# A software pipeline over graphs: second buffer for x3N, tick loop in pairs of ticks, and a new stage order

**Trace summary.** One profiled execution on the slowest core, in us unless ns is written; L12 is line 12 of the kernel. 1 busy time (PEld: TensorE's weight loads), 2 busy tenths in 40 slices (PEclk: granted clock), 3 DMA queues, 4 the chain that ended last, 5 costly groups with the idle time before them and its releaser, 6 DMA issues.

```text
span 1043.6 us, 17071 instructions
## 1 busy us (share of the span) xinstructions
PE 964.0 (92%) x5206; PEld 794.6 (76%) x5206; DVE 856.7 (82%) x2706; ACT 708.4 (68%) x1367; POOL 100.6 (10%) x100
## 2 busy tenths in 40 slices
PE   4999999999999999999987889999999999998772
PEld 3888888888888888888864578888888888887652
DVE  5788888888888888888887659888888999986653
ACT  3666666666666666666654658888888888886544
POOL 0000000000000000000001011111222222222100
PEclk9999999999999999999998999999999999999986
DMA  8000010000000000000000000000000000000000
GB/s 327 1 0 0 0 31 11 0 1 0 20 21 0 0 0 20 31 1 0 0 0 21 11 11 11 22 20 20 20 20 20 20 20 20 20 10 11 11 10 21
DMA packets 8525, 20.42 MB, mean 20 GB/s; under 512 B 944, under 2 KB 944, under 8 KB 7984
## 3 DMA queue, kind: packets, MB, share of 16 engines
q1 hardware_dynamic: 8496, 20.06, 5.2%
HBM read 11.67 MB, written 4.19 MB: 15 GB/s over the span
## 4 chain that ended last, share of the span: by engine, by line
PE 58%; issue 16%; ACT 13%; DVE 9%; POOL 3%; DMA 1%; ACTq 0%; POOLq 0%; DVEq 0%; SPq 0%
PE bank L327 7%; PE bank L328 7%; PE bank L330 7%; PE bank L359 5%; PE bank L361 5%; PE bank L360 5%; PE bank L335 4%; PE bank L320 3%; PE bank L322 3%; PE bank L321 3%; ACT edge L692 3%; ACT scaled L685 2%; DVE x2N L837 1%; PE bank L416 1%; PE bank L535 1%
## 5 line engine op out<-in xcount | busy, mean ns | idle before, releaser
L327 PE MATMUL bank<-adjT_hi,hN 128*128 128x512 f32 x384 | 157.9, 411 | 11.1 <-DVE adjT_lo L724 11.1
L328 PE MATMUL bank<-adjT_lo,hN 128*128 128x512 f32 x384 | 151.2, 394 | 0.0
L1081 POOL TENSOR_TENSOR rstd<-var_eps,minus_half 128x4 f32<-128x4 f32 x64 | 66.7, 1042 | 777.4 <-DVE var_eps L815 777.4
L577 ACT ACTIVATE work<-bank,bias_r 128x512 f32<-128x512 f32 x80 | 55.2, 690 | 108.2 <-PE bank L361 108.2
L330 PE MATMUL bank<-adjT_hi,hN 128*128 128x512 f32 x384 | 103.1, 390 | 0.0
L327 PEld LDWEIGHTS bank<-adjT_hi,hN 128*128 128x128 f32 x384 | 73.2, 191 | 29.5 <-issue 14.7
L328 PEld LDWEIGHTS bank<-adjT_lo,hN 128*128 128x128 f32 x384 | 73.1, 190 | 18.7 <-issue 3.9
L548 ACT ACTIVATE mT_hi<-bank 128x512 fp32r<-128x512 f32 x80 | 47.9, 599 | 57.0 <-PE bank L330 57.0
L330 PEld LDWEIGHTS bank<-adjT_hi,hN 128*128 128x128 f32 x384 | 72.4, 188 | 15.2
L535 PEld LDWEIGHTS bank<-yN,edge 128*128 128x128 f32 x512 | 63.0, 204 | 27.4 <-ACT yN L698 27.4
L535 PE MATMUL bank<-yN,edge 128*128 128x128 f32 x512 | 66.0, 291 | 15.4 <-ACT yN L698 15.0
(11 more groups left out here) (170 smaller groups left out, 2434.6 us busy)
## 6 DMA issues: line engine op xcount, KB each, us to landing
state<-x_tr SPq DMA_DIRECT2D x16, 256.0 KB, 2.7
x1N<-x_all SPq DMA_DIRECT2D x16, 256.0 KB, 2.3
out<-x_all SPq DMA_DIRECT2D x16, 256.0 KB, 2.0
x_all<-x_nat SPq DMA_DIRECT2D x3, 1024.0 KB, 14.9
adjT<-adj_tr SPq DMA_DIRECT2D x2, 512.0 KB, 5.7
edge<-adj_nat SPq DMA_DIRECT2D x1, 1024.0 KB, 11.1
x_all<-x_nat SPq DMA_DIRECT2D x1, 768.0 KB, 8.8
work<-temp_pack SPq DMA_DIRECT2D x1, 512.0 KB, 9.1
```

The costliest lines, as they stand in the source:

```text
L327: mm(psum, xN_hi[:, j, :], aT_hi[:, j, :], start=(j == 0), stop=False)
L328: mm(psum, xN_hi[:, j, :], aT_lo[:, j, :], start=False, stop=False)
L1081: nc.gpsimd.tensor_tensor(rstd[i][:, :], var_eps[i][:, :], minus_half[:, :], ALU.pow).then_inc(rstd_ready[i], 1)
```

**Old kernel.**

- median of 3 runs: 1047.35 us (1047.34 to 1050.47)
- profiled execution: 1045.44 us, span 1043.6 us
- busy over the span: PE, PEld: 964.0 us (92%), 794.6 us (76%)
- busy: DVE, ACT, POOL: 856.7 us (82%), 708.4 us (68%), 100.6 us (10%)
- mean granted clock of TensorE: 0.977
- chain that ended last, by engine: PE 58%, issue 16%, ACT 13%, DVE 9%, POOL 3%

**Computes.**

```python
x = _layernorm(x + L0(x, adj, ...))   # gated recurrent unit over the graph, 5 steps
# L1, attention over neighbours
h = x @ W
e = leaky_relu((h @ a_src)[:, :, None] + (h @ a_dst)[:, None, :], 0.2)
attn = softmax(where(adj + eye == 0, -1e9, e), axis=-1)
x = _layernorm(x + elu(attn @ h))
# L2, powers of the adjacency (1 to 3, for two equal adjacencies) and the input itself
x1 = adj @ x;  x2 = adj @ x1;  x3 = adj @ x2
x = _layernorm(x + sum_k(x_all[k] @ weight[k]))
# L3, pairwise scores, normalised over all pairs of a graph
e = (x @ a_i)[:, :, None] + (x @ a_j)[:, None, :]
e = (e - mean(e)) * rsqrt(var(e) + 1e-14) * adj + adj
alpha = softmax(where(e >= 0, e, 0.2 * e), axis=1)
x = _layernorm(x + sigmoid(alpha @ x))
```

**Patch.** Two tiles of `work`, free in the second part, hold x3N for two graphs in turn. The loop runs two ticks per iteration, so that the choice of tile is fixed in the code. Waits for the last reader of a reused buffer are written out. The lists of all four engines are rewritten: stages at the end of a tick are partly written at the head of the next, with a lag one higher, and some change places.

```diff
--- before.py
+++ after.py
@@ -104,7 +104,8 @@
         ex, rl, x2pre = wide("ex", [NT, D]), wide("rl", [NT, D]), wide("x2pre", [NT, D])
         x2T, uT, gN = wide("x2T", [N]), wide("uT", [N]), wide("gN", [NT, D])
         x2N, x3pre = wide("x2N", [NT, D]), wide("x3pre", [NT, D])
-        x3N, x3T, scaled = wide("x3N", [NT, D]), wide("x3T", [N]), wide("scaled", [2, N])
+        x3T, scaled = wide("x3T", [N]), wide("scaled", [2, N])
+        x3N = [work[:, i].rearrange("p (t d) -> p t d", t=NT) for i in (8, 9)]
         yN, sgN, x4pre = wide("yN", [NT, D]), wide("sgN", [NT, D]), wide("x4pre", [NT, D])
 
 
@@ -245,22 +246,31 @@
             group_steps(GROUPS - 1, final=True)
 
         LAG = 4
+        turn = [0]
+
+        def of_graph(pair):
+
+            return pair[turn[0]]
 
         def ticks(eng, order):
 
 
 
-            def tick(t):
+            def tick(t, odd):
                 for stage, lag, *args in order:
                     b = t - lag
                     if not isinstance(b, int) or 0 <= b < B:
+                        turn[0] = (odd + lag) % 2
                         stage(b, *args)
-            for t in range(LAG + 1):
-                tick(t)
-            with eng.Fori(LAG + 1, B, 1) as t:
-                tick(t)
-            for t in range(B, B + LAG):
-                tick(t)
+            deepest = max(lag for stage, lag, *args in order)
+            first = deepest + 3 + (B - deepest - 3) % 2
+            for t in range(first):
+                tick(t, t % 2)
+            with eng.Fori(first, B, 2) as t:
+                tick(t, first % 2)
+                tick(t + 1, (first + 1) % 2)
+            for t in range(B, B + deepest):
+                tick(t, t % 2)
 
         block = ctx.enter_context(nc.Block())
 
@@ -486,6 +496,7 @@
 
                 wait(pe, x2_copied, b + 1)
                 wait(pe, u_copied, b + 1)
+                wait(pe, x3pre_ready, b)
                 for t in range(NT):
                     psum = (B2, B0)[t // 2][:, (t % 2) * 2 * D:(t % 2 + 1) * 2 * D]
                     mm(psum, x2T[:, t * P:(t + 1) * P], w_x, start=(t % 2 == 0), stop=False,
@@ -510,7 +521,7 @@
 
             def x3_turn(b):
                 wait(pe, norm_done[2], b + 1)
-                transposes(B1, flat_(x3N)).then_inc(x3_turned, 1)
+                transposes(B1, flat_(of_graph(x3N))).then_inc(x3_turned, 1)
 
             def pair_mixed(b):
 
@@ -536,10 +547,10 @@
                                   start=(j == 0), stop=(j == NT - 1))
                 last.then_inc(gathered_ready, 1)
 
-            ticks(pe, ((twice, 3), (x1_turn, 0), (attend, 1, 0), (near_row, 0), (gather, 4), (attend, 1, 1),
-                  (attend, 1, 2), (attend, 1, 3), (x2_turn, 2), (x3_turn, 3), (project, 0),
-                  (adj_square, 0), (pair_mixed, 3), (once, 2), (pair_sums, 3), (pair_row, 3),
-                  (prob_turns, 0), (weigh, 2), (prob_turn_2, 0), (prob_turn_3, 0)))
+            ticks(pe, ((adj_square, 1), (prob_turns, 1), (weigh, 3), (prob_turn_2, 1), (prob_turn_3, 1),
+                   (twice, 3), (x1_turn, 0), (attend, 1, 0), (near_row, 0), (gather, 4),
+                   (x2_turn, 2), (project, 0), (attend, 1, 1), (attend, 1, 2), (x3_turn, 3),
+                   (attend, 1, 3), (pair_mixed, 3), (pair_row, 3), (pair_sums, 3), (once, 2)))
 
 
         @block.scalar
@@ -616,10 +627,12 @@
 
             def x1_cols(b):
                 wait(act, x1_turned, b + 1)
+                wait(act, projection_ready, b)
                 copy(x1T[:, :], A2[:, :]).then_inc(x1_copied, 1)
 
             def projected(b):
                 wait(act, projection_ready, b + 1)
+                wait(act, attended_ready, b)
                 copy(gatN[:, :, :], tiles(A1)).then_inc(projection_copied, 1)
 
             def line_exps(b, t):
@@ -638,6 +651,7 @@
             def elu_parts(b, func, dst, done):
                 wait(act, row_inv_ready, b + 1)
                 wait(act, attended_ready, b + 1)
+                wait(act, x2pre_ready, b)
                 for t in range(NT):
                     last = nc.scalar.activation(dst[:, t, :], A0[:, t * D:(t + 1) * D], func,
                                                 scale=row_inv[:, t:t + 1])
@@ -652,14 +666,17 @@
 
             def x2_high(b):
                 wait(act, norm_done[1], b + 1)
+                wait(act, u_ready, b)
                 copy(x2N_hi, x2N[:, :, :]).then_inc(x2_hi_ready, 1)
 
             def x2_cols(b):
                 wait(act, x2_turned, b + 1)
+                wait(act, g_ready, b)
                 copy(x2T[:, :], B0[:, :]).then_inc(x2_copied, 1)
 
             def u_cols(b):
                 wait(act, u_ready, b + 1)
+                wait(act, g_ready, b)
                 copy(uT[:, :], B1[:, :]).then_inc(u_copied, 1)
 
             def g_rows(b):
@@ -695,7 +712,7 @@
             def shares(b):
                 wait(act, column_inv_ready, b + 1)
                 for j in range(NT):
-                    last = nc.scalar.activation(yN[:, j, :], x3N[:, j, :], ACT.Copy, scale=col_inv[:, j:j + 1])
+                    last = nc.scalar.activation(yN[:, j, :], of_graph(x3N)[:, j, :], ACT.Copy, scale=col_inv[:, j:j + 1])
                 last.then_inc(shares_ready, 1)
 
             def sigmoid(b):
@@ -706,12 +723,13 @@
                 nc.scalar.activation(sgN[:, :, :], sgN[:, :, :], ACT.Copy, scale=0.5,
                     bias=0.5).then_inc(sigmoid_ready, 1)
 
-            ticks(act, ((prob_cols, 1, 3), (edge_exp, 4, 2), (edge_exp, 4, 3), (x1_cols, 0), (shares, 4),
-                   (x2_high, 2), (sigmoid, 4), (line_exps, 0, 0), (line_exps, 0, 1), (x3_cols, 3),
-                   (line_exps, 0, 2), (elu_relu, 1), (line_exps, 0, 3), (adj2_rows, 0), (elu_exp, 1),
-                   (x2_cols, 2), (u_cols, 2), (normed, 3, 0), (projected, 0), (normed, 3, 1),
-                   (prob_cols, 0, 0), (normed, 3, 2), (normed, 3, 3), (prob_cols, 0, 1), (g_rows, 2),
-                   (normalise, 4, 3), (edge_exp, 3, 0), (prob_cols, 0, 2), (edge_exp, 3, 1)))
+            ticks(act, ((prob_cols, 1, 2), (edge_exp, 4, 1), (edge_exp, 4, 2), (prob_cols, 1, 3),
+                   (edge_exp, 4, 3), (x1_cols, 0), (shares, 4), (adj2_rows, 1),
+                   (normalise, 5, 3), (x2_high, 2), (sigmoid, 4), (line_exps, 0, 0),
+                   (line_exps, 0, 1), (x3_cols, 3), (line_exps, 0, 2), (elu_exp, 1),
+                   (elu_relu, 1), (line_exps, 0, 3), (x2_cols, 2), (normed, 3, 0), (u_cols, 2),
+                   (normed, 3, 1), (projected, 0), (normed, 3, 2), (normed, 3, 3),
+                   (prob_cols, 0, 0), (prob_cols, 0, 1), (g_rows, 2), (edge_exp, 3, 0)))
 
 
         @block.vector
@@ -827,12 +845,15 @@
 
             def normalise(b, i, half=None):
 
-                src, dst = ln_source(b, i), (tile_of(one(b)), tile_of(x2N), tile_of(x3N))[i]
+                src, dst = ln_source(b, i), (tile_of(one(b)), tile_of(x2N), tile_of(of_graph(x3N)))[i]
                 wait(dve, rstd_ready[i], b + 1)
                 if i == 1:
                     wait(dve, x3pre_ready, b)
+                    wait(dve, x2_turned, b)
+                    wait(dve, x2_lo_ready, b)
                 if i == 2:
-                    wait(dve, x4pre_ready, b + 1)
+                    wait(dve, x4pre_ready, b)
+                    wait(dve, shares_ready, b - 1)
                 for t in range(NT) if half is None else (2 * half, 2 * half + 1):
                     last = ts(dst(t), src(t), moments[i][:, t, 0:1], rstd[i][:, t:t + 1], ALU.subtract,
                             ALU.mult)
@@ -967,6 +988,8 @@
 
             def row_inverse(b):
                 wait(dve, probs_ready, b * NT + NT)
+                wait(dve, elu_exp_ready, b)
+                wait(dve, elu_relu_ready, b)
                 nc.vector.reciprocal(row_inv[:, :], row_sum[:, :]).then_inc(row_inv_ready, 1)
 
             def last_group(b, part):
@@ -1002,6 +1025,7 @@
             def pair_moments(b):
 
                 wait(dve, pq_ready, b + 1)
+                wait(dve, pair_sums_ready, b)
                 nc.vector.bn_stats(e_stats[:, :], C0[:, :]).then_inc(pair_stats_ready, 1)
                 wait(dve, pair_stats_ready, b + 1)
                 carry(4)
@@ -1017,7 +1041,7 @@
                 wait(dve, columns_ready, b)
                 carry(11)
                 for t in range(NT):
-                    last = nc.vector.tensor_tensor_reduce(product[:, 1, t, :], x3N[:, t, :], a_j_row[:,
+                    last = nc.vector.tensor_tensor_reduce(product[:, 1, t, :], of_graph(x3N)[:, t, :], a_j_row[:,
                             :], 1.0, 0.0,
                                                           ALU.mult, ALU.add, q_cols[:, t:t + 1])
                 last.then_inc(q_cols_ready, 1)
@@ -1059,17 +1083,19 @@
             def sigmoid_residual(b):
                 wait(dve, sigmoid_ready, b + 1)
                 wait(dve, norm_done[3], b)
```

(26 more changed lines are left out.)

**Forecast.** Bound by hand-overs, no engine full: 10.5 less 0.6, 1.3, 2.9 and 12.7 less 0.86 gave a 26.0 us tick, about 25.5 with earlier copies; 0.5 us gained in some 15 ticks gave 1040 us, 8 in 10 between 1029 and 1052.

**After the run.** Run time went down by 1.6%.

The change made the kernel faster by 16.5 us: 1031.8 us median (1030.88 to 1033.12, 4 runs) against 1048.27 us (1047.34 to 1050.47, 4 runs), a ratio of 0.9841 with a 95% interval of 0.9820 to 0.9862. The profiled execution took 1031.43 us, with a span of 1029.6 us.

A forecast was written before the change was run, and what follows sets the result against it.

The forecast's parts named there:

- What bounds the kernel: Second part, one tick of 26.20 us: no engine is full, hand-overs set the period; VectorE alone needs 23.6 us.
- the gain in a tick, 0.5 us: Steady tick of the second part: 0.2 to 0.8 us saved, taken as 0.5, in some 15 ticks, 7.5 us in all.
- Gather start to pair statistics: First leg of the new chain: 10.5 us, less about 0.6 for one probability maximum that moves behind the statistics.
- statistics and sums: Pair statistics and pair sums, ahead of the adjacency product in the new chain: 1.3 us.
- the product: Adjacency product on TensorE, now behind the pair sums in the new chain: 2.9 us.
- the leg from the transposes to the gather: Last leg of the new chain, from the transposes of the probabilities: 12.7 us less the 0.86 idle.
- Both idle gaps close: TensorE's weight loads: idle 0.79 us before the probabilities' transposes and 0.86 before the gather should vanish, through earlier pair sums.
- The last normalisation as a risk: ScalarE, between shares and sigmoid: with the pair-sum wait, might delay the chain 0.5 us a tick, about 1054 us; slower: 0.23.
- The wait at the pair sums: TensorE stands about 2 us for the pair statistics, only 1.65 us coming back; part of the slower case, chance 0.23.
- The rotation moves only the loop boundary: Writing the tick from another starting stage, together with the pairs of ticks, shifts only the loop boundary; no cost priced.
- The second x3N "changes little": Second x3N tile: little effect, because the residual reading the old graph still stands ahead of the write in VectorE's order.
- The fill and the drain keep their dependences.: First and last ticks of the pipeline: dependences unchanged; no separate gain priced.

**Why the prediction had the direction right and half the size.**

The prediction was 1040 us, a gain of 7.5 us over the 1047.35 us known then; the measured gain was 16.5 us, 1048.3 to 1031.8 us.

**The main cause.** One tick of the pipeline is a loop through all engines: gather, sigmoid, x3N, pair statistics, transposes of the probabilities, back to the gather. The change shortens it from 26.2 to 25.2 us, 12.2 us in the twelve ticks between the first and the thirteenth gather, and the stretch from there to the end by 4.3 us. The new lists bring the larger part: with one x3N tile and one tick per iteration, as before the change, they still took 1037.9 us and 25.4 us a tick, so the second tile and the pairs of ticks are worth 6 us. Two moves in the lists are needed for the gain: with the pair sums put back behind the adjacency product the new kernel took 1047.2 us, with the last layer's normalisation put back among ScalarE's copies 1051.0 us. A third, the new place of VectorE's loop branch, keeps the pairs of ticks from costing: with the branch put back to its old place, all stages in the same sequence, the kernel took 1044.7 us. These are not terms of a sum: undone one by one they cost 15.4, 19.2 and 12.9 us, more together than the gain. Into the old kernel, the normalisation alone brought 8.4 us (1040.4 us against 1048.8 us in the same series), and the pair sums alone cost 12 us (1060.1 us).

**What bounds the kernel** was read rightly: no engine, but hand-overs within a tick. VectorE was busy for 45.1 us of 50 before and 46.3 after.

**The step that failed: the gain in a tick, 0.5 us.** The prediction added up a new chain of 26.0 us, took 25.5 us for copies that might come earlier, and then the middle of 0.2 to 0.8 us as the gain. Measured were 1.0 us (26.19 to 25.17 us), and 1.5 us in each of the last three ticks. Gather start to pair statistics was put at 9.9 us (10.5 less 0.6) and measured 9.7; statistics and sums at 1.3, measured 1.2; the product at 2.9, measured 2.7; the leg from the transposes to the gather at 11.9, measured 11.6 to 11.9. The loop was the right frame, and each term is a little high, nearly all one way: that makes the 0.8 us between 26.0 and 25.2. What shortens the last leg was not understood, as the next points show.

**"Both idle gaps close"** was half wrong. The 0.79 us ahead of the transposes of the probabilities closed; the 0.86 us ahead of the gather stayed. In the kernel before, the exponentials did hold up ScalarE's copy of x1 and the shares behind it, as assumed. In the new one they end 0.6 us before that copy, which now waits for TensorE's own transposes of x1, so the gap is there again. What closed instead were shorter waits for ScalarE's copies on the same leg (0.53, 0.52 and 0.25 us of idle weight loads), because ScalarE had 1.65 us less to do among them. The right total of that leg came from a wrong reason, so it was luck.

**The last normalisation as a risk** had the wrong sign. It was feared that it would delay the sigmoid, since it now stands between the shares and the sigmoid; there ScalarE waits for the gather anyway (1.87 us still, with the 1.64 us of normalisation done ahead of it). It is that move which shortens the leg from the transposes to the gather: 12.6 to 12.8 us with it undone, 11.6 to 11.9 us with it.

**The wait at the pair sums** was foreseen at about 2 us and is 1.20 us of idle weight loads. It is worth its price only since the lists of ScalarE and VectorE use the early sums. In the old lists ScalarE's copy of u stood ahead of the first scaled row and waited 1.30 us for the adjacency product, so the sums came early for nobody. The prediction priced TensorE's list without reading the lists of those who receive from it.

**"The rotation moves only the loop boundary"** was taken as free. It did not spoil the number, but it was the largest oversight: in the old place the branch costs VectorE 3.6 to 3.8 us in every second tick with two ticks in the body, and every such wait reaches the gather. In the new place no gap is seen. The traces show instructions being loaded again in every pass of the loop in the old place (14 transfers of 8 KB between 785 and 920 us) and none in the new one. The pairs of ticks, without the new lists, would have been a loss: with the four old lists the new code took 1054.4 us, 6 us over the kernel before.

**The second x3N "changes little"** was nearly right: the write starts 0.60 instead of 0.79 us after the residual, 0.2 us on the loop in each tick. The reason given was wrong: the order on VectorE did not make the tile useless, since before the change the write also waited for the end of the read.

**"The fill and the drain keep their dependences."** The dependences stay, but the last three ticks, which were priced at 0.5 us each like all others, gave 4.5 us. With the normalisation moved alone, the stretch from the thirteenth gather to the end fell from 90.2 to 86.9 us, and with the new code but the old lists to 87.3 us; so more than one part of the change shortens it, and which waits went there was not read.

**What stays open.** Code is loaded again at VectorE's branch in one place and not in the other; why, and how much of the 3 to 4 us it makes, no run tells. Nor does one tell why the branch costs 0.45 us with one tick in the body, where nothing is loaded. How the 6 us of the machinery divide between the tile and the pairs was seen in part only. The two moves together in the old lists were not run, so what the other changes of place in the four lists are worth is not known.

**What to carry to other kernels.**

In a pipeline of fixed lists, write the tick as a loop through all engines with its legs and follow every moved stage to whoever receives it: an early result is worth something only if the receiver's list has it ahead of the next wait, and a stage with slack belongs where its engine waits anyway. A loop branch is a stage too: above all after the body grows, look for idle time without a releaser at the first instruction of the body and for transfers of instructions in that stretch, and if both are there, try another boundary. If single moves undone each cost nearly the whole gain, they are links of one loop, and their prices do not add.

**What the runs showed of the hardware.**

- The same instruction sequence on VectorE lost 3.62 to 3.83 us at each loop branch in one place of the body (three branches, body of two ticks), with two transfers of instructions, 8 KB each, inside each of these gaps. In another place it lost nothing visible, and no instructions were transferred between 785 and 920 us. With one tick in the body the old place lost 0.44 to 0.45 us, without transfers in that stretch.
- Two VectorE instructions of 128x512 and 128x128 elements, the first taking 0.69 us, started 0.60 us apart without a wait between them and 0.79 us apart with one. The Trainium skill (VectorE: DVE Perf Modes, The DRAIN you can't avoid) reports a chain of copies in which a semaphore behind each cost nothing extra; here it cost 0.19 us, and the measurement decides. The wait held the second back until the first had ended; without it they overlap by 0.09 us.
